# Attention probabilities divided by their sums on GpSimd ahead of P times V

**Profiler page.** One profiled execution on the slowest core, in us unless ns is written; L12 is line 12 of the kernel. 1 busy time (PEld: TensorE's weight loads), 2 busy tenths in 40 slices (PEclk: granted clock), 3 DMA queues, 4 the chain that ended last, 5 costly groups with the idle time before them and its releaser, 6 DMA issues.

```text
span 766.5 us, 16665 instructions
## 1 busy us (share of the span) xinstructions
PE 680.5 (89%) x5079; PEld 583.8 (76%) x5079; DVE 639.3 (83%) x1625; ACT 497.2 (65%) x1003; POOL 346.0 (45%) x382
## 2 busy tenths in 40 slices
PE   0689999999999999999999999951199999999993
PEld 0467888888888888888888888741089999999992
DVE  7679999989999999999999997747759888888761
ACT  1468889888898888898898898941014433334420
POOL 1325355546546546556446545311022565444533
PEclk9979999999999999999999999995569999999997
DMA  7301022101101101101100000005001565544422
GB/s 200 98 0 34 28 83 73 46 14 32 44 12 32 44 12 32 44 12 32 39 12 11 18 2 18 19 14 170 0 26 50 134 159 147 147 120 115 104 25 24
DMA packets 29591, 42.61 MB, mean 56 GB/s; under 512 B 3456, under 2 KB 23744, under 8 KB 29440
## 3 DMA queue, kind: packets, MB, share of 16 engines
q1 hardware_dynamic: 23920, 34.78, 14.8%
q0 software_dynamic: 5632, 7.34, 5.9%
HBM read 34.78 MB, written 7.34 MB: 55 GB/s over the span
## 4 chain that ended last, share of the span: by engine, by line
PE 82%; DVE 7%; issue 3%; SPq 2%; ACT 2%; DMA 1%; POOL 1%; DVEq 0%; POOLq 0%; ACTq 0%
PE bankK L407 20%; PE bankV L407 19%; PE bankS L407 10%; PE bankO L1552 7%; PE bankP L1537 7%; PE bankS L1528 4%; PE bankS L1530 3%; PE bankT L1504 3%; DVE hit L1263 2%; PE bankT L1563 2%; PE bankT L1462 1%; DMA b_rows<-in_L_ffn_b_dram 1%; PE bankO L1700 1%; PE bankT L1513 1%; PE bankT L1594 1%
## 5 line engine op out<-in xcount | busy, mean ns | idle before, releaser
L517 POOL TENSOR_TENSOR rnorm<-ss_max,minus_half 122x8 f32<-122x8 f32 (+1 forms) x80 | 135.8, 1697 | 6.7
L407 PE MATMUL bankK<-even 128*122 128x512 f32 x384 | 103.6, 406 | 8.2 <-DVE even L1094 5.8
L407 PE MATMUL bankV<-even 128*122 128x512 f32 x384 | 106.5, 413 | 0.1
L734 ACT ACTIVATE prob<-negs,least 112x488 f32<-112x488 f32 x128 | 89.7, 703 | 25.4 <-DVE least L1026 24.9
L892 ACT ACTIVATE hid<-bankS,b1T 128x448 f32<-128x448 f32 x64 | 40.7, 635 | 97.7 <-PE bankS L407 97.7
L1026 DVE CUSTOM_DVE_ANT_0 negs<-bankS,nm 112x488 f32<-112x488 f32 x128 | 84.1, 658 | 14.3 <-PE bankS L1530 9.2
L407 PEld LDWEIGHTS bankK<-even 128*122 128x122 f32 x384 | 70.2, 187 | 28.8 <-DVE even L1094 6.2
L588 POOL DMA_INDIRECT ex<-tokens_scratch,idx x32 | 42.4, 1324 | 107.0 <-issue 79.0
L1106 DVE TENSOR_TENSOR kT<-bankT,kT 64x488 fp32r<-64x488 f32 x128 | 85.0, 664 | 3.9 <-ACT kT L704 0.7
L407 PEld LDWEIGHTS bankV<-even 128*122 128x122 f32 x384 | 68.8, 189 | 15.4 <-DVE y_o L1055 0.3
L741 ACT ACTIVATE pT<-bankP 122x448 f32<-122x448 f32 x128 | 69.7, 544 | 10.4 <-PE bankP L1537 9.1
(11 more groups left out here) (224 smaller groups left out, 1522.6 us busy)
## 6 DMA issues: line engine op xcount, KB each, us to landing
raw<-in_L_ffn_W_dram SPq DMA_DIRECT2D x16, 1024.0 KB, 5.7
ctx_in<-in_ctx_dram SPq DMA_DIRECT2D x16, 375.0 KB
x_in<-in_x_dram SPq DMA_DIRECT2D x16, 112.0 KB
x_res<-in_x_dram SPq DMA_DIRECT2D x16, 112.0 KB, 2.2
out_dram<-x SPq DMA_DIRECT2D x16, 112.0 KB, 1.9
tokens_scratch<-x SPq DMA_DIRECT2D x16, 112.0 KB, 1.9
raw<-in_L_xattn_Wkv_dram SPq DMA_DIRECT2D x1, 1024.0 KB, 10.7
b_all<-in_L_ffn_b_dram SPq DMA_DIRECT2D x1, 896.0 KB, 5.2
```

The costliest lines, as they stand in the source:

```text
L407: mm = nc.tensor.matmul(out, lhs(a), rhs(b), start=first and n == 0, stop=last and n == 2)
L517: nc.gpsimd.tensor_tensor(rnorm[0:rows, m, :], ss_max[0:rows, m, :], minus_half[0:rows, 0:H], ALU.pow).then_inc(rn_done, 1)
L734: nc.scalar.activation(prob[:, h % 2, :], negs[:, h % 2, :], ACT.Exp, bias=least[:, h:h + 1], scale=-1.0, accum_out=den[:, par, h:h + 1]). ...
```

**Timings so far.**

| | before |
|---|---|
| median of 3 runs (range) | 765.84 us (764.77 to 767.94) |
| the profiled execution: its time / its span | 768.66 us / 766.5 us |
| busy in the span: PE, DVE, ACT, POOL | 680.5, 639.3, 497.2, 346.0 us |
| share of the chain that ended last: PE, DVE, ACT, POOL | 82%, 7%, 2%, 1% |
| granted TensorE clock, mean | 0.954 |

**Computes.**

```python
x, latents = layer_norm(ctx), layer_norm(layer_norm(x_in))
q = latents @ Wq
k, v = split(concat([x, latents], 1) @ Wkv)
q = l2norm(q) * q_scale; k = l2norm(k) * k_scale
sim = where(mask, einsum('bhid,bhjd->bhij', q, k) * 8, -max)
out = einsum('bhij,bhjd->bhid', softmax(sim), v)
x1 = x_in + tanh(g0) * layer_norm(out @ Wo)
# then: x1 + tanh(g1) * ffn(layer_norm(x1)); in the ffn each of 8 experts
# takes its 448 best tokens, two products with a gelu between, scattered back
```

**Modification.** The exponential is written over its own input, in a prob tile of four heads instead of two. VectorE takes the reciprocals of the sums per pair of heads (four small ones instead of one). GpSimd multiplies each head's probabilities in place with its reciprocal, and TensorE transposes what it leaves. P times V is issued for four heads at once, in two places of a slot (heads 0 to 3 in the own slot, 4 to 7 in the next) where it was in four. The spreading of the reciprocals, its eviction and the normalisation of the product go; the high and low parts of the output are taken from bankO directly. The gate's norm moves from VectorE to GpSimd. The transposes' PSUM banks are dealt out anew, pT holds eight heads, and the order of all four engines in a slot is another one. Transposes of P now come later: those of heads 6 and 7 in the next slot, where it was that of head 7.

```diff
-        negs = sb("negs", [S, 2, KP])
-        prob = sb("prob", [S, 2, KP])
+        prob = sb("prob", [S, 4, KP])
-        pT = sb("pT", [P, 4, KT, S])
-        rden_rows = sb("rden_rows", [P, KI, S])
-        on = sb("on", [P, KI, S])
+        pT = sb("pT", [P, H, KT, S])
 # GpSimd
+                def scale_p(k, h):
+                    b, _, _ = slot.at(k)
+                    wait_for(pool, rden_done, H // 2 * b + h // 2 + 1)
+                    settle(pool)
+                    nc.gpsimd.tensor_scalar(prob[:, h % 4, :], prob[:, h % 4, :], rden[:, h:h + 1], None, ALU.mult).then_inc(scaled, 1)
+                def gate_norm():
...
+                    nc.gpsimd.tensor_scalar(x2[:, par, :], x1[:, par, :], mv_g[:, 0:1], rstd_g[:, :],
+                                            ALU.subtract, ALU.mult).then_inc(x2_done, 1)
 # GpSimd's slot: scale(-1,6) scale(-1,7) norm_rstd rnorms(0) gate_rstd gate_norm scale(0,0)
 #   rnorms(1) rnorms(2) scale(0,1) scale(0,2) rnorms(3) scale(0,3) rnorms(4) scale(0,4)
 #   output_rstd scale(0,5) residual
 # ScalarE
-                wait_for(act, p_full, H * b + h - 1)
-                nc.scalar.activation(prob[:, h % 2, :], negs[:, h % 2, :], ACT.Exp, bias=least[:, h:h + 1],
+                nc.scalar.activation(prob[:, h % 4, :], prob[:, h % 4, :], ACT.Exp, bias=least[:, h:h + 1],
                                      scale=-1.0, accum_out=den[:, par, h:h + 1]).then_inc(exp_done, 1)
-            def empty_rden(slot):
...
-                nc.scalar.activation(oT[:, 0, :, :], on[:, :, :], ACT.Copy).then_inc(o_high, 1)
+                nc.scalar.activation(oT[:, 0, :, :], pieces(KI, S)(bankO), ACT.Copy).then_inc(o_high, 1)
 # VectorE
-                wait_for(dve, exp_done, H * b + h - 1)
+                wait_for(dve, p_full, H * b + h - 3)
-                nc.vector.tensor_tensor_reduce(negs[:, h % 2, :], bankS[0:S, h % 2, 0:KP], nm[:, par, :], 1.0, MIN_START,
+                nc.vector.tensor_tensor_reduce(prob[:, h % 4, :], bankS[0:S, h % 2, 0:KP], nm[:, par, :], 1.0, MIN_START,
-                nc.vector.reciprocal(rden[:, :], den[:, par, :]).then_inc(rden_done, 1)
-            def normalise(slot):
...
-                nc.vector.tensor_tensor(on[:, :, :], pieces(KI, S)(bankO), rden_rows[:, :, :], ALU.mult).then_inc(on_done, 1)
+            def divide(slot, k, pair):
...
+                nc.vector.reciprocal(rden[:, 2 * pair:2 * pair + 2], den[:, par, 2 * pair:2 * pair + 2]).then_inc(rden_done, 1)
 # TensorE
             def transpose_p(n, h):
-                wait_for(pe, exp_done, n)
+                wait_for(pe, scaled, n)
-            def attend(slot, k, pair):
+            def attend(slot, k, half):
-                wait_for(pe, p_free, H * b + 2 * pair + 2)
+                wait_for(pe, p_free, H * b + 4 * half + 4)
+                for pair in (2 * half, 2 * half + 1):
...
-            def spread_rden(slot):
...
 # TensorE's slot: scores(0..1) keys(0) transpose_p(6) scores(2) values(0) transpose_p(7) keys(1)
 #   attend(-1,1) keys(2) scores(3) transpose_k(0) transpose_p(0) scores(4) transpose_x2 keys(3)
 #   transpose_k(1) values(1) queries transpose_p(1) transpose_k(2) values(2) gate_logits scores(5)
 #   transpose_p(2) scores(6) transpose_k(3) project_out transpose_p(3) transpose_q scores(7)
 #   transpose_p(4) attend(0,0) transpose_x(0) transpose_p(5) transpose_x(1) values(3)
```

More of the change, by code:

```diff
@@ L79, in flamingo_block_kernel @@
     out_rows = out.rearrange("b t d -> (b t) d")
-    T_ORDER = ("x2T", "oT", "gate", "kT0", "kT1", "kT2", "kT3", "qT", "xT0", "xT1")
-    T_BANK1 = ("kT0", "kT2", "qT", "x2T", "xT1")
+    T_ORDER = ("kT0", "x2T", "kT1", "kT2", "gate", "kT3", "qT", "xT0", "xT1")
+    T_BANK1 = ("kT1", "kT3", "x2T", "gate", "xT0")
     V_FIRST = 3
@@ L91, in t_present @@
         return [n for n in T_ORDER
-                if t_bank_of(n) == bank and (slot.tail if n == "oT" else slot.gate if n in ("x2T", "gate")
+                if t_bank_of(n) == bank and (slot.gate if n in ("x2T", "gate")
                     else slot.norm if n in ("xT0", "xT1") else slot.project)]
@@ L102, in t_before @@
         if slot.steady or 2 <= slot.s <= B - 2:
-            return start + (slot.s - 2) * (len(T_ORDER) // 2)
+            return start + (slot.s - 2) * sum(1 for n in T_ORDER if t_bank_of(n) == bank)
         if slot.s < 2:
@@ L113, in highs_present @@
     def highs_present(slot):
-        return [n for n in T_ORDER if n not in ("oT", "x2T", "gate") and n in t_present(slot, t_bank_of(n))]
+        return [n for n in T_ORDER if n not in ("x2T", "gate") and n in t_present(slot, t_bank_of(n))]
     def high_number(slot, name):
@@ L352, in flamingo_block_kernel @@
         pv_done = sem("pv_done")
-        rden_done, on_done = sem("rden_done"), sem("on_done")
+        rden_done, scaled = sem("rden_done"), sem("scaled")
         o_high, o_low = sem("o_high"), sem("o_low")
@@ L525, in output_rstd @@
                     nc.gpsimd.tensor_tensor(rstd_o[:, :], ve_o[:, :], minus_half[0:S, 0:1], ALU.pow).then_inc(wo_rstd, 1)
+                def scale_p(k, h):
[4 more added lines that the diff above has]
+                def gate_norm():
+                    b, par, n = slot.at(-2)
+                    wait_for(pool, g_rstd, b + 1)
+                    wait_for(pool, x2_out[par], 16 * (n + 1))
+                    settle(pool)
+                    nc.gpsimd.tensor_scalar(x2[:, par, :], x1[:, par, :], mv_g[:, 0:1], rstd_g[:, :],
+                                            ALU.subtract, ALU.mult).then_inc(x2_done, 1)
                 def residual_and_bias():
@@ L565, in do @@
                     residual_and_bias()
-                if slot.gate:
-                    gate_rstd()
+                if slot.tail:
+                    scale_p(-1, 6)
+                    scale_p(-1, 7)
                 if slot.norm:
@@ L571, in do @@
                     rnorms(0)
+                if slot.gate:
+                    gate_rstd()
+                    gate_norm()
+                if slot.heads:
+                    scale_p(0, 0)
+                if slot.project:
                     rnorms(1)
                     rnorms(2)
+                if slot.heads:
+                    scale_p(0, 1)
+                    scale_p(0, 2)
+                if slot.project:
                     rnorms(3)
+                if slot.heads:
+                    scale_p(0, 3)
+                if slot.project:
                     rnorms(4)
+                if slot.heads:
+                    scale_p(0, 4)
                 if slot.tail:
                     output_rstd()
+                if slot.heads:
+                    scale_p(0, 5)
+                if slot.tail:
                     if not short_way(slot):
@@ L728, in exp @@
                 wait_for(act, neg_done, H * b + h + 1)
-                wait_for(act, p_full, H * b + h - 1)
                 if h == 0:
-                    wait_for(act, rden_done, b - 1)
-                nc.scalar.activation(prob[:, h % 2, :], negs[:, h % 2, :], ACT.Exp, bias=least[:, h:h + 1],
+                    wait_for(act, rden_done, H // 2 * (b - 1))
+                nc.scalar.activation(prob[:, h % 4, :], prob[:, h % 4, :], ACT.Exp, bias=least[:, h:h + 1],
                                      scale=-1.0, accum_out=den[:, par, h:h + 1]).then_inc(exp_done, 1)
@@ L787, in do @@
                     square_k(slot, 0)
+                if slot.tail:
+                    empty_p(done - 1, 6)
+                if slot.project:
                     copy_k(slot, 0)
                 if slot.tail:
-                    empty_p(done, H - 1)
+                    empty_p(done, 7)
                 if slot.heads:
@@ L796, in do @@
                 if slot.heads:
-                    empty_p(done + 1, 0)
+                    exp(slot, 2)
+                if ahead:
+                    first_high1(0)
+                if slot.project:
+                    empty_v(slot, 0)
+                if slot.tail:
+                    high_o(slot)
+                if slot.project:
+                    square_k(slot, 2)
+                    copy_k(slot, 2)
+                    empty_k(slot, 0)
                 if slot.gate:
@@ L800, in do @@
                 if slot.heads:
[L801 to L805, removed]
-                if slot.project:
[L807 to L817, removed]
+                    exp(slot, 3)
+                if slot.project:
                     square_k(slot, 3)
                     copy_k(slot, 3)
+                if slot.heads:
+                    empty_p(done + 1, 0)
+                if slot.project:
                     empty_k(slot, 1)
                     empty_v(slot, 1)
[L822 to L831, removed]
                 if slot.heads:
@@ L835, in do @@
                     first_high1(1)
+                if slot.project:
+                    square_k(slot, 4)
+                if slot.heads:
+                    empty_p(done + 2, 1)
+                if slot.project:
```

(135 more changed lines are left out.)

33 lines of the change are left out of this document (6 added, 27 removed).

**Estimate beforehand.** TensorE was taken to bound the steady periods of 29.13 us; 1.07 us less per batch is 17 us over 16 batches, waits give back 4, the last two slots about even: 765.8 - 17 + 4 = 753 us, range 743 to 770.

**Effect.** The kernel now needs 9.4% more time.

| | before | after |
|---|---|---|
| median (range) | 766.89 us (764.77 to 769.63) | 838.95 us (838.29 to 839.36) |
| ratio, 95% interval | | 1.094 (1.090 to 1.098) |
| span of the profiled execution | 766.5 us | 837.3 us |
| busy: PE, DVE, ACT, POOL | 680.5, 639.3, 497.2, 346.0 us | 690.3, 640.8, 500.1, 570.7 us |
| granted TensorE clock, mean | 0.954 | 0.930 |

The kernel became 9.4% slower where 753 us was forecast. All of it lies in the attention (71.5 us); what follows took the same time. A period is the distance between the output statistics of two batches in a row. The twelve middle periods, four microseconds longer each, make 49.5 of the 71.5 us; the first output came 8.6 us later, and the end of the attention behind the twelve took 13.5 us more. In the chain, "issue" is time in which an engine waited for nothing that the profile shows.

A forecast was written before the change was run, and what follows sets the result against it.

The forecast's parts named there:

- TensorE sets the time, so what leaves it counts, as long as no other engine fills up: In the fourteen or so steady periods, TensorE is busy in all of 29.13 us, VectorE 27.51, ScalarE 25.66, GpSimd 15.85.
- A multiplication takes about 1.0 us along the slope of a two-input operation: On GpSimd, each of eight 112x488 multiplications per batch takes about 1.0 us, 8.0 us in all.
- The gate's norm on GpSimd: 0.7 us: In each batch, the gate's norm adds 0.7 us to GpSimd and takes about 0.38 off VectorE.
- GpSimd fits by sum, 24.6 of 28.05 us, and waits give back a quarter, 4 us: GpSimd's queue per period: 15.85 + 8.0 + 0.7 = 24.6 us; waits behind key norms and later transpositions cost 4 us overall.
- TensorE loses 1.07 us per batch (0.77 for the products that spread the reciprocals, 0.3 for two exits fewer from P times V): In the steady periods, TensorE's work falls by about 1.07 us per batch, 17 us over 16, period near 28.05 us.
- the exits: Work just behind a P times V section is longer; two sections instead of four save some 0.3 us per batch.
- In the last two slots about even: There spreading, its eviction and normalisation leave the chain; a reciprocal, a scaling and a longer P times V enter: about even.
- The strongest way to slower is GpSimd's queue delaying key norms and probabilities, 773 us: TensorE waits on both in each period, which becomes 29.6 us, giving 773 us; slower by over 0.5% had 0.15.

**Why the prediction was wrong.**

Forecast were 753 us, down from 765.8; measured were 838.95 us, up from 766.89, a ratio of 1.094 (1.090 to 1.098). The main cause is the load on GpSimd's one queue. Eight multiplications of 112x488 per batch took 1.55 us each, and the gate's norm 1.87 us; GpSimd went from 15.85 to 29.79 us of work per period (the distance from one batch to the next in the middle), the period from 29.13 to 33.18 us. With only eight of the 488 columns multiplied the kernel took 787.9 us, with the gate's norm back on VectorE 810.2 us, with both 771.0 us: 68 of the 72 us come back. With the multiplications kept in full but taken off the way of the probabilities it still took 834.3 us (one run), so the load is enough and the added hops are not needed. The load reaches TensorE in two ways: TensorE waits for the divided probabilities (2.7 of its 4.15 idle us in a period), and VectorE, which feeds it, waits for the keys' reciprocal norms in the same queue (3.7 us). The 18 us from 771 down to the forecast have other causes: TensorE's work gave back 0.16 us a period and not 1.07, and the end of the attention grew.

Step by step:

- **TensorE sets the time, so what leaves it counts, as long as no other engine fills up.** The first half held: with VectorE relieved by 0.8 us a period the kernel before stayed at a period of 29.17 us with TensorE busy throughout. The condition is what broke.
- **A multiplication takes about 1.0 us along the slope of a two-input operation.** This is the step that failed, and the largest: with its width taken away 51 of the 72 us came back. The slope came from 0.59 us at 128 columns and 0.74 at 256, 1.2 ns a column, for another operation. The multiplication by a column of scalars took 1.51 us (median) at 488 columns and 0.31 at 8: 2.5 ns a column. Eight times 0.55 us are 4.4 us per batch.
- **The gate's norm on GpSimd: 0.7 us.** Same failure: 1.87 us in the mean, 1.23 at its shortest. It has two scalar operands and two arithmetic steps. The 0.7 us had no source given; it is near the 0.74 us of an addition of the same size.
- **GpSimd fits by sum, 24.6 of 28.05 us, and waits give back a quarter, 4 us.** This failed too. The sum was 29.8, more than the period that was forecast. And fitting by sum was too weak a test: with narrow multiplications GpSimd had 20.8 us of work in a period of 30.5 and TensorE was idle for 1.5 of it, since a key norm and a division stood behind 4.1 us of gate work; with the gate's norm moved off as well the period was 28.97. An engine that serves two others in order has to be read by the longest bunch ahead of an urgent item.
- **TensorE loses 1.07 us per batch (0.77 for the products that spread the reciprocals, 0.3 for two exits fewer from P times V).** With most of the price on GpSimd taken away, its busy time fell by 0.55 us, from 29.13 to 28.58, and 0.39 us of new idle time left a period of 28.97: 0.16 us saved, not 1.07. The spreading did go. What the exits were to save was more than paid again: the second transpose of the next rows, now behind a wait for VectorE, took 0.54 us where one had taken 0.32, and the value product behind it 1.59 where it had taken 1.42; the other 0.13 us are not placed. Ahead of that transpose stands a chain of 7.5 us on VectorE that begins with a score product of TensorE's own. Cutting VectorE's sum by 0.8 us elsewhere in the slot gave 0.10 us, so the sum is not it. Whether another order would give it back stays open.
- **In the last two slots about even.** In the change itself this failed: the last two outputs took 41.3 us where they had taken 33.0, and from there to the search for the experts' tokens 10.1 instead of 7.1. Two things can be named. Two sections of P times V there ran at a granted clock of 0.50 and 0.52, the lower level of 1.2 GHz, and took 3.3 us each where one in the middle, at 1.00, took 1.7: 3.2 us more together. Ahead of them TensorE had stood waiting for divided probabilities, 2.1 and 0.4 us before the one, 2.5 and 0.9 before the other (rows below). The other is 1.8 us on a small GpSimd operation, told below. With only eight columns multiplied the last two outputs took 33.4 us at a clock of 1.00, which is even. With both edits made the attention ended 3.8 us later than before: the first output was 0.7 us later, thirteen periods were 3.1 us shorter, the last two outputs, at a clock of 0.88 and 0.83, took 4.1 us more, and the end 2.0 us more.
- **The strongest way to slower is GpSimd's queue delaying key norms and probabilities, 773 us.** The mechanism was right, its size 66 us too small: it was priced with the same 1.0 us.

The two slow sections of P times V in the kernel after (window in us, its length, busy times of PE, PEld, DVE, ACT and POOL; the clock is the third number from the end):

```profile
554.80:558.10 3.30, 3.29 (x33) 3.02 (x33) 0.17 (x1) 2.27 (x5) 2.92 (x3) 0.50 0.12 35
576.85:580.13 3.28, 3.28 (x33) 3.00 (x34) 0.00 (x0) 0.00 (x0) 1.03 (x1) 0.52 0.12 35
```

**What to carry to other kernels.**

Price an operation on GpSimd from the same operation with the same kind of operands, and not from a slope of another one; if the trace has none, the range must hold the case in which it fills that engine. Where an idle engine is given work, look for what urgent items already stand in its queue: what they wait for is the longest bunch ahead, and a third of the period free does not help them. Work taken out of a full TensorE shows in the time only as far as nothing is paid again where the new order makes it wait: here 0.16 of 1.07 us a period.

**What the runs showed of the hardware.**

GpSimd's multiplication by a column of scalars, all 128 of them (shortest/median/longest ns), in the kernel after:

```profile
L529 POOL TENSOR_SCALAR prob<-prob,rden x128: 1493/1513/2038, 61.7 to 574.1; 112x488 f32<-112x488 f32 x128
```

And with eight columns:

```profile
L529 POOL TENSOR_SCALAR prob<-prob,rden x128: 302/313/1204, 61.6 to 522.6; 112x8 f32<-112x8 f32 x128
```

At 3.1 ns a column it is more than twice as slow as VectorE with two inputs (0.68 us for 512 columns). The gate's norm, the same operation on both engines, took 0.38 us on VectorE and 1.23 us at its shortest on GpSimd. The Trainium skill, page "GPSIMD Engine Reference", section 4.1 "Engine selection", calls one-input operations there roughly line-rate and two-input ones about twice as slow as VectorE's; here the one-input operation cost 2.5 ns a column and the two-input ones 1.2 (from 0.59 us at 128 columns to 0.74 at 256), and the measurement decides.

A GpSimd operation can be stretched by one of VectorE. At the end of the attention of the kernel after, adding a constant to one column took 2.06 us, and ended within 0.1 us of a VectorE subtraction of two SBUF operands that had begun just before:

```profile
586.69 2.26 DVE L1146 TENSOR_TENSOR even<-raw,even 128x2048 fp32r<-128x2048 f32 x1
586.98 2.06 POOL L565 TENSOR_SCALAR ve_g<-mv_g 112x1 f32<-112x1 f32 x1 [1.68 <-DVE mv_g L1099]
```

In the kernel before, the subtraction stood behind the gate's norm, and the same addition took a tenth of that:

```profile
518.44 0.22 POOL L552 TENSOR_SCALAR ve_g<-mv_g 112x1 f32<-112x1 f32 x1 [1.67 <-DVE mv_g L1080]
...
519.68 2.28 DVE L1135 TENSOR_TENSOR even<-raw,even 128x2048 fp32r<-128x2048 f32 x1
```

That is 1.8 us at the end which the new order of VectorE costs alone. The Trainium skill, page "SBUF — State Buffer", section "Who interferes with whom", says that a VectorE instruction with two SBUF inputs contends with a GpSimd instruction that reads SBUF, and that the shared ports are an exclusive lock; with this the trace agrees. It may also be why the gate's norm took 2.05 us amid VectorE's two-input work and 1.23 us alone, and the root ahead of it 1.25 instead of 0.57 us; no run here took that work away. The multiplications themselves were hardly touched: their median is 20 ns over their shortest. VectorE was slowed instead: once a period its multiplication of the keys by their norms, two SBUF operands too, began 0.2 us behind a multiplication on GpSimd and took 1.01 us, where in the kernel with eight columns it never took over 0.70:

```profile
207.57 1.52 POOL L529 TENSOR_SCALAR prob<-prob,rden 112x488 f32<-112x488 f32 x1
207.78 1.01 DVE L1035 TENSOR_TENSOR kn<-kraw,rnorm 122x512 f32<-122x512 f32 x1 [0.90 <-POOL rnorm L514]
```
